# An order of its own for the last attention turn and the tail of a decoder layer, with the last expert rows in parts and ring space asked for row by row

## The chip, the cores and the metric

The kernel runs on one core of a Trainium2 chip. Its time is the device time of one launch in microseconds (us); lower is better. The core has five engines that run side by side and meet at semaphores: TensorE (PE), VectorE (DVE), ScalarE (ACT), GpSimd (POOL) and SyncE (SP).

## The reference: one decoder layer in float32

The input is 2 x 512 tokens of width 256. Three blocks are added to the residual, each on a layer-normalised input (the third on the residual itself):

```python
x = x + attn(layernorm(x), ...)             # linear attention by exponential features, then a feed-forward with elu
x = x + xattn(layernorm(x), ctx_1024, ...)  # cross attention: 16 heads of 64, one K and V for all heads,
                                            # 1024 context rows, beside a gated feed-forward
x = x + ffn(x, ...)                         # 8 heads each choose 10 of 4096 experts
```

The last block is the one that matters here. Of each token and head, the ten best of 64 x 64 key pairs are chosen; each chosen expert has a row of `W_down` and a row of `W_up`:

```python
scores = softmax(vals, axis=-1)
h = einsum('bsd,bshkd->bshk', x, w_down)
h = gelu(h) * scores
out = einsum('bshk,bshkd->bsd', h, w_up)
```

So every token reads 80 expert rows, each 512 values wide (256 down, 256 up).

## The kernel before

The 1024 tokens are 8 tiles of 128. A tile is the unit of all work; with one token in each of the 128 partitions, "row i of a tile" below is the gather that brings each token its i-th expert, 0 to 79, ten to a group, eight groups to a tile.

A setup prepares keys and values. Then follow ten turns, written out as straight code for TensorE, ScalarE and VectorE by `turn_of(t)`. Turn t holds, in an order written by hand that is the same in all turns: the 16 cross-attention heads of tile t; the linear attention and feed-forward of tile t + 1; the choice of experts for tile t - 1; and the expert rows of groups 2 to 7 of tile t - 2 and of groups 0 and 1 of tile t - 1 (`group(t, k)` with `CARRY = 2` turns a place k in the turn into a tile and a group). What does not exist (`real`) is left out. So turn 7 is the last with attention, and turns 8 and 9, the tail, hold only expert work: the choice for tile 7, and groups 2 to 7 of tile 6 and all of tile 7.

One head h goes: scores on TensorE into bank 0 of PSUM (L1322, `scores`), maximum on VectorE (L851), exponential on ScalarE (L479), eight transposes on TensorE (L1103), a copy on ScalarE (L485), and every second head the product with the values (L1344). There is one score buffer, so the scores of head h + 1 wait for the exponential of head h.

One expert row goes: an indirect gather issued by GpSimd (L308) into one of 20 ring places (`RING`); a dot product with the token on VectorE (`dot`, L709); after ten rows a gelu on ScalarE (L439) and a product with the softmax weight on VectorE (`weights`, L719); a diagonal block of 128 x 128 for each row on ScalarE (`blocks`, L448), which is written over the place's first half; and a TensorE product of that block with the place's second half, added up in PSUM over all 80 rows (`expert_rows`, L1363). That product frees the place. `blocks` and `expert_rows` signal and wait in halves of five rows, and GpSimd asks for ring space in halves of five:

```python
if i % HALF == 0:
    pool.wait_ge(rows_used, t * NE + (g * TOPK + i + HALF))
```

`rows_used` starts at 20, so this lets a half start when the five rows 20 places back have been used.

The choice of a tile's experts (`choose`) is a sequence of 15 steps on VectorE, called by `next(steps, None)` from places in the turn: two rounds of finding the ten best values and their positions, then the arithmetic on the positions. `commit_experts(u, part)` (L833) copies the finished indices to where GpSimd reads them: part 0 the first 60 rows, part 1 the last 20. GpSimd's loop over tiles waits for part 0 at row 0 and for part 1 at row 60. `commit(u)` copies the softmax weights, after ScalarE has brought in the new token values (`next_rows`). In `turn_of` both parts are committed together, behind the dots of the old tile's group 7.

`change_tile` on ScalarE copies the finished sum out (L460) and starts the next one; SyncE stores it.

## Time and profile before

| | us |
|---|---|
| median of 3 runs | 1482.46 |
| lowest and highest run | 1480.57, 1483.85 |
| profiled execution, its own time | 1478.58 |
| span of the profiled execution | 1476.6 |

| engine | busy us | share of the span |
|---|---|---|
| TensorE | 1222.3 | 83% |
| VectorE | 971.1 | 66% |
| ScalarE | 727.3 | 49% |
| GpSimd | 642.4 | 44% |

The span runs from the first to the last instruction. Busy shares are averages over stages with different limits, so each stage is read by itself. The chain of work that ended last has GpSimd's gathers (L308) with 10% of the span and the transfers that they start with 6%.

### The profile page before, as it was taken

What the parts mean: (1) busy time and instruction counts of PE and PEld (TensorE: products, weight loads), DVE (VectorE), ACT (ScalarE), POOL (GpSimd) and SP (SyncE); (2) the same over time, 40 slices, a digit from 0 to 9 for tenths busy, and PEclk for the clock granted to TensorE, in tenths of its full rate; (3) what the DMA queues carried; (4) which work ended last, traced back from release to release, by engine and by line L of the source; (5) the groups of instructions that cost most, each with busy time, mean ns of one, the idle gap of its engine ahead of it and who ended that gap; (6) DMA issues with size and microseconds to landing.
All of it is one profiled execution on the core that took longest, in us unless ns stands there. A gap on an engine that the chain in (4) does not pass through costs nothing.

```text
span 1476.6 us, 22895 instructions
## 1 busy us (share of the span) xinstructions
PE 1222.3 (83%) x7630; PEld 895.3 (61%) x7630; DVE 971.1 (66%) x3955; ACT 727.3 (49%) x1386; POOL 642.4 (44%) x658
## 2 busy tenths in 40 slices
PE   4996888988789999999999989999999797744355
PEld 3552564674567677667866776777678574533244
DVE  5653233447876987797698769877986874475332
ACT  1223124433454765576477647765765575322212
POOL 1000000000164654575365646565654665476774
PEclk9998999998999999999999999999999999977777
DMA  9012010000164665565465645565654665475664
GB/s 354 41 37 82 0 47 0 1 12 8 30 177 136 174 193 147 160 189 157 126 178 156 171 136 167 157 184 142 171 149 138 179 178 152 122 199 157 189 199 138
DMA packets 68288, 196.88 MB, mean 133 GB/s; under 512 B 12273, under 2 KB 23889, under 8 KB 67538
## 3 DMA queue, kind: packets, MB, share of 16 engines
q0 software_dynamic: 51536, 169.06, 40.0%
q1 hardware_dynamic: 15362, 22.23, 4.3%
q10 hardware_dynamic: 1280, 4.20, 1.1%
q8 instruction: 60, 0.98, 0.3%
q14 instruction: 50, 0.41, 0.1%
HBM read 189.15 MB, written 2.10 MB: 130 GB/s over the span
## 4 chain that ended last, share of the span: by engine, by line
PE 42%; DVE 23%; POOL 11%; issue 9%; DMA 6%; ACT 6%; DVEq 2%; SPq 0%; POOLq 0%; ACTq 0%
PE ps L1074 16%; POOL region L308 10%; PE ps L1363 7%; DMA region<-in_table,experts 6%; DVE nmx L851 5%; DVE region L709 4%; PE ps L1103 4%; PE ps L1322 4%; PE ps L1097 3%; PE ps L1344 2%; ACT T L479 2%; DVEq L598 1%; DVE topi L901 1%; DVE T L893 1%; PE ps L1411 1%
## 5 line engine op out<-in xcount | busy, mean ns | idle before, releaser
L308 POOL DMA_INDIRECT region<-in_table,experts x640 | 635.8, 993 | 718.2 <-issue 472.8
L1363 PE MATMUL ps<-region 128*128 128x256 f32 x1280 | 331.9, 412 | 98.0 <-ACT region L448 98.0
L1363 PEld LDWEIGHTS ps<-region 128*128 128x128 f32 x1280 | 257.6, 207 | 181.1 <-ACT region L448 110.2
L709 DVE CUSTOM_DVE_ANT_0 region<-region,xc 128x256 f32<-128x256 f32 x640 | 240.3, 423 | 116.2 <-DMA region<-in_table,experts 112.6
L851 DVE TENSOR_REDUCE nmx<-ps 128x1 f32<-128x1024 f32 x128 | 156.5, 1223 | 100.8 <-PE ps L1322 97.9
L448 ACT ACTIVATE region<-ident,hdot 128x128 f32<-128x128 f32 x640 | 197.8, 389 | 20.4 <-DVE hdot L719 20.3
L485 ACT ACTIVATE T<-ps 128x1024 f32<-128x1024 f32 x128 | 130.2, 1018 | 137.5 <-PE ps L1103 137.3
L1103 PE MATMUL ps<-ident,T 128*128 128x128 f32 x1088 | 149.6, 283 | 45.1 <-ACT T L479 45.0
L1103 PEld LDWEIGHTS ps<-ident,T 128*128 128x128 f32 x1088 | 120.9, 144 | 103.1 <-ACT T L479 64.6
L479 ACT ACTIVATE T<-ps,nmx 128x1024 f32<-128x1024 f32 x128 | 142.5, 1113 | 75.3 <-DVE nmx L851 74.5
L1322 PE MATMUL ps<-kT,T 64*128 64x512 f32 x256 | 147.7, 658 | 30.5 <-ACT T L479 21.4
L1322 PE MATMUL ps<-kT,qT_swap 64*128 64x512 f32 x256 | 148.0, 659 | 7.2 <-ACT T L479 7.2
L1344 PE MATMUL ps<-T,vx 128*64 128x128 f32 x2048 | 127.6, 278 | 15.5 <-ACT T L485 15.4
L1344 PEld LDWEIGHTS ps<-T,vx 128*64 128x64 f32 x2048 | 112.0, 138 | 40.8 <-ACT T L485 20.5
L439 ACT ACTIVATE hdot<-hdot 128x10 f32<-128x10 f32 x64 | 13.5, 210 | 140.9 <-DVE hdot L709 140.6
L1322 PEld LDWEIGHTS ps<-kT,T 64*128 64x128 f32 x256 | 38.5, 188 | 54.4 <-ACT T L479 35.5
L1074 PE MATMUL ps<-T 128*128 128x512 f32 (+1 forms) x192 | 67.3, 499 | 3.2 <-issue 3.2
L1074 PE MATMUL ps<-xnT,region 128*128 128x128 f32 x512 | 59.6, 275 | 0.0
L1074 PEld LDWEIGHTS ps<-xnT,region 128*128 128x128 f32 x512 | 58.9, 192 | 0.4
L439 ACT ACT_TABLE_LOAD x45 | 57.7, 1283 | 0.8
L709 DVE DVE_READ_ACCUMULATOR2_ANT hdot<- 128x1 f32 x640 | 53.0, 83 | 0.0
L1322 PEld LDWEIGHTS ps<-kT,qT_swap 64*128 64x128 f32 x256 | 38.5, 188 | 18.4 <-ACT T L479 9.4
(198 smaller groups left out, 1576.0 us busy)
## 6 DMA issues: line engine op xcount, KB each, us to landing
region<-in_table,experts POOLq DMA_INDIRECT x640, 3.7
qT_swap<-T ACTq DMA_DIRECT2D x16, 256.0 KB, 3.4
w2ox<-in_ctx SPq DMA_DIRECT2D x1, 2048.0 KB, 14.0
region<-in_Wff SPq DMA_DIRECT2D x1, 2048.0 KB, 11.8
vecs<-in_vecs POOLq DMA_DIRECT2D x1, 1152.0 KB, 8.1
T<-in_x SPq DMA_DIRECT2D x1, 1024.0 KB, 5.8
region<-in_WkT SPq DMA_DIRECT2D x1, 1024.0 KB, 8.3
T<-in_Wk SPq DMA_DIRECT2D x1, 1024.0 KB, 10.2
```

What stands on the lines that cost most here:

```text
L308: pool.indirect_dma_start(rows[:, slot, :], None, a["table"], bass.IndirectOffsetOnAxis(experts[:, g * TOPK + i:g * TOPK + i + 1], 0)).the ...
L439: act.activation(glu[:, g * TOPK:(g + 1) * TOPK], hdot[:, g * TOPK:(g + 1) * TOPK], ACT.Gelu).then_inc(gelu_done, 1)
L448: ins = act.activation(rows[:, j % RING, 0:P], ident[:], ACT.Copy, scale=wgt[:, j:j + 1])
L479: act.activation(probs, ps[:, 0, :], ACT.Exp, bias=nmx[:, h:h + 1], accum_out=den[:, h:h + 1]).then_inc(p_sb, 1)
L485: act.activation(PT[h % 2], ps[:, 2, :], ACT.Copy).then_inc(pT_sb, 1)
L709: ins = dve.tensor_tensor_reduce(rows[:, slot, 0:D], rows[:, slot, 0:D], xc[:], 1.0, 0.0, ALU.mult, ALU.add, hdot[:, j:j + 1])
L851: dve.tensor_reduce(nmx[:, h:h + 1], ps[:, 0, :], AX.X, ALU.max, negate=True).then_inc(s_max, 1)
L1074: ins = pe.matmul(dst, lhsT, rhs, start=(n == 0), stop=(n == len(pairs) - 1))
L1103: ins = pe.transpose(ps[:, slot, c * P:(c + 1) * P], src[:, c * P:(c + 1) * P], ident[:])
L1322: ins = pe.matmul(ps[:, 0, n * 512:(n + 1) * 512], q[half, pair], kT[half, first + 4 * n:first + 4 * n + 4, :].rearrange("p c k -> p (c k) ...
L1344: ins = pe.matmul(pv_out[n * DH:(n + 1) * DH, pair], vx[:, t // TPB * KC + k, :], PT[n][:, k * P:(k + 1) * P], start=(k == 0), stop=(k == ...
L1363: pe.matmul(expert_sum, rows[:, slot, 0:P], rows[:, slot, D:2 * D], start=False, stop=(j == NE - 1), skip_group_check=True).then_inc(rows_ ...
```

## The change

Three things change. First, turns 0 to 6 keep `turn_of`, and what were turns 7, 8 and 9 is written out call by call for each of the three engines: the same pieces in another order, with groups named by tile and group. Second, the last group of the last tile (rows 70 to 79 of tile 7) goes in parts of 5, 3 and 2 rows, each with its own gelu, weights, blocks and products. Third, GpSimd asks for ring space before every row, in all tiles.

```diff
+LAST_PARTS = ((0, 5), (5, 8), (8, 10))
...
                         slot = (g % 2) * TOPK + i
-                        if i % HALF == 0:
-                            pool.wait_ge(rows_used, t * NE + (g * TOPK + i + HALF))
-                            pool.sem_inc(passed_pool, 1)
+                        pool.wait_ge(rows_used, t * NE + (g * TOPK + i + 1))
+                        pool.sem_inc(passed_pool, 1)
                         pool.indirect_dma_start(
...
+            def gelu_part(part):
+                first, end = LAST_PARTS[part]
+                act.wait_ge(dots, TILES * EH + part)
+                act.activation(glu[:, NE - TOPK + first:NE - TOPK + end], hdot[:, NE - TOPK + first:NE - TOPK + end],
+                               ACT.Gelu).then_inc(gelu_done, 1)
...
+            def blocks_part(part):
+                act.wait_ge(wgt_ready, TILES * EH + part)
+                first, end = LAST_PARTS[part]
+                for j in range(NE - TOPK + first, NE - TOPK + end):
+                    ins = act.activation(rows[:, j % RING, 0:P], ident[:], ACT.Copy, scale=wgt[:, j:j + 1])
+                ins.then_inc(diag_ready, 1)
...
+            def dots_part(part):
+                first, end = LAST_PARTS[part]
+                for j in range(NE - TOPK + first, NE - TOPK + end):
+                    ins = dot(TILES - 1, j)
+                if end < TOPK:
+                    ins.then_inc(dots, 1)
...
-            for t in range(TILES + 2):
+            for t in range(TILES - 1):
                 turn_of(t)
+            last = TILES - 1
+            steps, last_steps = choose(last - 1), choose(last)
...
+            def rows_part(part):
+                pe.wait_ge(diag_ready, TILES * EH * 2 - 1 + part)
+                first, end = LAST_PARTS[part]
+                for j in range(NE - TOPK + first, NE - TOPK + end):
+                    pe.matmul(expert_sum, rows[:, j % RING, 0:P], rows[:, j % RING, D:2 * D], start=False,
+                              stop=(j == NE - 1), skip_group_check=True).then_inc(rows_used, 1)
```

Three places show how instructions move. In the rows a name is the program's tensor: `experts` the committed indices, `vecs` holds the indices before the commit, `posn`, `digits` and `T` are the choosing steps' operands, `hdot` a group's dots, `nmx` a head's maximum, `region` the ring. Line numbers of the change are its own.

The first place is VectorE in the last attention turn, where tile 6's indices are committed. Before, behind the dots of tile 5's group 7 and ahead of head 10's maximum:

```order
L709 ISA hdot 128x1
L864 TENSOR_TENSOR T<-ps,T 128x512
L938 TENSOR_TENSOR T<-posn,digits 128x800
L939 TENSOR_TENSOR T<-T,topi 128x800
L941 TENSOR_REDUCE posn<-T 128x80
L943 SCALAR_TENSOR_TENSOR vecs<-posn 128x80
L833 COPY experts<-vecs 128x60
L833 COPY experts<-vecs 128x20
L851 TENSOR_REDUCE nmx<-ps 128x1
```

Now, behind head 11's maximum, with both digit passes ahead of it:

```order
L986 TENSOR_REDUCE nmx<-ps 128x1
L842 TENSOR_TENSOR hdot<-hdot,pk 128x10
L1073 TENSOR_TENSOR T<-posn,digits 128x800
L1074 TENSOR_TENSOR T<-T,topi 128x800
L1076 TENSOR_REDUCE posn<-T 128x80
L1073 TENSOR_TENSOR T<-posn,digits 128x800
L1074 TENSOR_TENSOR T<-T,topi 128x800
L1076 TENSOR_REDUCE posn<-T 128x80
L1078 SCALAR_TENSOR_TENSOR vecs<-posn 128x80
L968 COPY experts<-vecs 128x60
```

The commit of the first 60 indices now stands ahead of the last five dots of tile 5, and the commit of the last 20 behind them; both stand one maximum later than before.

The second place is VectorE in the tail, where tile 7's indices are committed. Before, the first digit pass, ten dots of tile 6's group 7 (their rows left out but for the first two), the second pass and the commit:

```order
L938 TENSOR_TENSOR T<-posn,digits 128x800
L939 TENSOR_TENSOR T<-T,topi 128x800
L941 TENSOR_REDUCE posn<-T 128x80
L709 ISA region,hdot<-region,xc 128x256
L709 ISA hdot 128x1
...
L938 TENSOR_TENSOR T<-posn,digits 128x800
L939 TENSOR_TENSOR T<-T,topi 128x800
L941 TENSOR_REDUCE posn<-T 128x80
L943 SCALAR_TENSOR_TENSOR vecs<-posn 128x80
L833 COPY experts<-vecs 128x60
L833 COPY experts<-vecs 128x20
```

Now:

```order
L1073 TENSOR_TENSOR T<-posn,digits 128x800
L1074 TENSOR_TENSOR T<-T,topi 128x800
L1076 TENSOR_REDUCE posn<-T 128x80
L842 TENSOR_TENSOR hdot<-hdot,pk 128x10
L1073 TENSOR_TENSOR T<-posn,digits 128x800
L1074 TENSOR_TENSOR T<-T,topi 128x800
L1076 TENSOR_REDUCE posn<-T 128x80
L1078 SCALAR_TENSOR_TENSOR vecs<-posn 128x80
L968 COPY experts<-vecs 128x60
L832 ISA region,hdot<-region,xc 128x256
L832 ISA hdot 128x1
```

The first 60 indices are now committed ahead of the ten dots of group 7; the last 20 follow behind them and behind `commit`. Further up, tile 7's query addition (L1010 of the change) stands behind the ten dots of tile 6's group 3, and the 30 dots of groups 4 to 6 stand between the choosing steps.

The third place is the end of ScalarE's program. Before, the last group's gelu and ten blocks, and the copy out:

```order
L439 ACTIVATE hdot<-hdot 128x10
L448 ACTIVATE region<-ident,hdot 128x128 x10
L439 ACTIVATE hdot<-hdot 128x10
L448 ACTIVATE region<-ident,hdot 128x128 x10
L460 ACTIVATE out_buf<-ps 128x256
```

Now:

```order
L438 ACTIVATE hdot<-hdot 128x10
L446 ACTIVATE region<-ident,hdot 128x128 x10
L452 ACTIVATE hdot<-hdot 128x5
L459 ACTIVATE region<-ident,hdot 128x128 x5
L452 ACTIVATE hdot<-hdot 128x3
L459 ACTIVATE region<-ident,hdot 128x128 x3
L452 ACTIVATE hdot<-hdot 128x2
L459 ACTIVATE region<-ident,hdot 128x128 x2
L471 ACTIVATE out_buf<-ps 128x256
```

The last ten rows are three groups of their own, on ScalarE as on VectorE and TensorE.

On TensorE the expert rows of the last turn stand at other heads. Of tile 5 the halves 3.1 (rows 35 to 39) and 5.1 (rows 55 to 59), which free the ring for rows 55 to 59 and 75 to 79, stand behind head 4's transposes and behind head 10's scores; of tile 6, group 2's first half stands between tile 7's query product and its score product, and its second half behind the latter. On VectorE dots stand directly ahead of the maxima of heads 2, 7, 9, 11 and 15 (with weights between at 7 and 15). In the tail a group's weights call follows its own group's dots, but for group 4 of tile 6 and group 5 of tile 7, where five dots of the next group come first; before, that was so at group 0 of tile 7.

## Rows read from the trace of the kernel before

**Rows 1.** Stretches: from:to, us; busy (instructions) PE, PEld, DVE, ACT, POOL; clock; DMA.
```profile
813.00:951.00 138.00, 128.90 (x892) 97.51 (x890) 111.04 (x475) 89.29 (x169) 79.27 (x80) 1.00 0.56 159
...
1148.00:1225.00 77.00, 65.45 (x434) 46.90 (x430) 63.12 (x327) 53.05 (x99) 47.56 (x48) 0.96 0.60 169
...
1285.90:1355.00 69.10, 31.32 (x105) 24.40 (x103) 51.43 (x314) 17.04 (x59) 45.51 (x47) 0.78 0.64 181
1355.00:1461.50 106.50, 52.33 (x160) 40.93 (x160) 35.66 (x165) 28.42 (x90) 79.52 (x80) 0.74 0.68 193
1461.50:1476.60 15.10, 6.31 (x20) 4.96 (x20) 1.47 (x7) 3.62 (x12) 0.94 (x1) 0.77 0.15 48
```

**Rows 2.** Waits from 1285 to the end, GpSimd: us in total, times, longest.
```profile
POOL region L308 <- issue: 35.9, 118, 0.3
```

**Rows 3.** GpSimd's time line: start, us; in brackets the idle time before and its releaser.
```profile
1225.40 0.94 POOL L308 DMA_INDIRECT region<-in_table,experts  x1 [8.47 <-DVE experts L833]
...
1255.91 0.94 POOL L308 DMA_INDIRECT region<-in_table,experts  x1 [5.20 <-PE ps L1363]
...
1280.95 0.95 POOL L308 DMA_INDIRECT region<-in_table,experts  x1 [12.61 <-PE ps L1363]
...
1346.19 0.95 POOL L308 DMA_INDIRECT region<-in_table,experts  x1 [0.30 <-issue]
1355.00 0.95 POOL L308 DMA_INDIRECT region<-in_table,experts  x1 [7.86 <-DVE experts L833]
...
1383.86 0.94 POOL L308 DMA_INDIRECT region<-in_table,experts  x1 [3.22 <-PE ps L1363]
...
1396.77 1.16 POOL L308 DMA_INDIRECT region<-in_table,experts  x1 [0.30 <-issue]
...
1461.49 0.95 POOL L308 DMA_INDIRECT region<-in_table,experts  x1 [0.30 <-issue]
```

**Rows 4.** The page: span; the gathers' issues with the median us to landing.
```profile
span 1476.6 us, 22895 instructions
...
region<-in_table,experts POOLq DMA_INDIRECT x640, 3.7
```

**Rows 5.** Time line of ScalarE and TensorE at the end of the kernel.
```profile
1465.90 3.03 ACT L448 ACTIVATE region<-ident,hdot 128x128 f32<-128x128 f32 x10 [0.24 <-DVE hdot L719]
1467.52 6.31 PE L1363 MATMUL ps<-region 128*128 128x256 f32 x20 [7.05 <-ACT region L448]
1473.87 0.39 ACT L460 ACTIVATE out_buf<-ps 128x256 f32<-128x256 f32 x1 [4.94 <-PE ps L1363]
```

**Rows 6.** VectorE from 1285.9 to 1354.1: stretch; groups with busy us and idle before.
```profile
1285.90:1354.10 68.20, 51.35 (x314) 0.78 0.64 184
...
L709 DVE CUSTOM_DVE_ANT_0 region<-region,xc 128x256 f32<-128x256 f32 x50 | 19.3, 425 | 14.7 <-DMA region<-in_table,experts 13.9
...
L719 DVE TENSOR_TENSOR hdot<-hdot,pk 128x10 f32<-128x10 f32 x5 | 0.8, 170 | 0.5 <-ACT hdot L439 0.3
```

**Rows 7.** VectorE's time line in the last turn: head 0's maximum, commit, head 10's maximum.
```profile
1148.52 1.23 DVE L851 TENSOR_REDUCE nmx<-ps 128x1 f32<-128x1024 f32 x1 [1.31 <-PE ps L1322]
...
1224.23 0.28 DVE L833 COPY experts<-vecs 128x60 uint32<-128x60 uint32 x2
1224.41 1.22 DVE L851 TENSOR_REDUCE nmx<-ps 128x1 f32<-128x1024 f32 x1
```

**Rows 8.** Time lines around head 10 of turn 6: VectorE, ScalarE, TensorE.
```profile
1082.69 0.43 DVE L709 CUSTOM_DVE_ANT_0 region<-region,xc 128x256 f32<-128x256 f32 x1 [1.59 <-DMA region<-in_table,experts]
...
1089.24 1.11 ACT L479 ACTIVATE T<-ps,nmx 128x1024 f32<-128x1024 f32 x1 [1.03 <-DVE nmx L851]
...
1090.50 1.09 PE L1103 MATMUL ps<-ident,T 128*128 128x128 f32 x8 [1.33 <-ACT T L479]
```

**Rows 9.** Time line around one long gather in the tail.
```profile
1341.43 0.99 DVE L939 TENSOR_TENSOR T<-T,topi 128x800 f32<-128x800 f32 x1
1341.50 1.74 POOL L308 DMA_INDIRECT region<-in_table,experts  x1 [0.30 <-issue]
```

More of the change, by code:

```diff
@@ L1064, in _ @@
             maximum(0, 0)
-            for t in range(TILES + 2):
+            for t in range(TILES - 1):
                 turn_of(t)
+            last = TILES - 1
+            steps, last_steps = choose(last - 1), choose(last)
+            weights(last - 2, 2)
+            next(steps, None)
+            next(steps, None)
+            maximum(last, 1)
+            dots_half(last - 2, 3, 0)
+            dots_half(last - 2, 3, 1)
+            maximum(last, 2)
+            next(steps, None)
+            next(steps, None)
@@ new lines, in _ @@
+            maximum(last, 3)
+            weights(last - 2, 3)
+            next(steps, None)
+            next(steps, None)
+            next(steps, None)
+            dots_half(last - 2, 4, 0)
+            maximum(last, 4)
+            dots_half(last - 2, 4, 1)
+            maximum(last, 5)
+            weights(last - 2, 4)
+            next(steps, None)
+            next(steps, None)
+            maximum(last, 6)
+            dots_half(last - 2, 5, 0)
+            dots_half(last - 2, 5, 1)
+            weights(last - 2, 5)
@@ new lines, in _ @@
+            maximum(last, 7)
+            next(steps, None)
+            next(steps, None)
+            next(steps, None)
+            maximum(last, 8)
+            dots_half(last - 2, 6, 0)
+            dots_half(last - 2, 6, 1)
+            maximum(last, 9)
+            reciprocals(last, 0)
+            maximum(last, 10)
+            normalise_heads(last, 0)
+            dots_half(last - 2, 7, 0)
+            maximum(last, 11)
+            weights(last - 2, 6)
+            next(steps, None)
+            next(steps, None)
@@ new lines, in _ @@
+            commit_experts(last - 1, 0)
+            next(steps, None)
+            dots_half(last - 2, 7, 1)
+            commit_experts(last - 1, 1)
+            weights(last - 2, 7)
+            maximum(last, 12)
+            maximum(last, 13)
+            maximum(last, 14)
+            commit(last - 1)
+            dots_half(last - 1, 0, 0)
+            dots_half(last - 1, 0, 1)
+            weights(last - 1, 0)
+            maximum(last, 15)
+            dots_half(last - 1, 1, 0)
+            dots_half(last - 1, 1, 1)
@@ new lines, in _ @@
+            dots_half(last - 1, 6, 0)
+            next(last_steps, None)
+            dots_half(last - 1, 6, 1)
+            next(last_steps, None)
+            weights(last - 1, 6)
+            next(last_steps, None)
+            commit_experts(last, 0)
+            dots_half(last - 1, 7, 0)
+            dots_half(last - 1, 7, 1)
+            next(last_steps, None)
+            weights(last - 1, 7)
+            commit(last)
+            commit_experts(last, 1)
+            dots_half(last, 0, 0)
@@ L1529, in _ @@
             scores(0, 0)
-            for t in range(TILES + 2):
+            for t in range(TILES - 1):
                 turn_of(t)
+            last = TILES - 1
+            scores(last, 1)
+            transposes(last, 0)
+            expert_rows(last - 2, 2, 0)
+            scores(last, 2)
+            transposes(last, 1)
+            feed_forward(last, 0)
+            scores(last, 3)
+            expert_rows(last - 2, 2, 1)
+            values(last, 0)
+            transposes(last, 2)
+            expert_rows(last - 2, 3, 0)
```

397 lines of the change are left out of this document (323 added, 74 removed).

## The prediction, made before the changed kernel was run

> **What bounds the kernel now.** I read the table of stretches first, then GpSimd's own time line, then the waits of single engines. The reader is to see two different regimes. Through the six steady turns TensorE is the bound; from the last attention turn on, the bound is one chain that runs through GpSimd: it issues the 640 gathers one after the other, and nothing after an expert row's gather can start before the row has landed.
>
> The stretches [rows 1] show the change of regime: from 813 to 951, one steady turn, TensorE is busy 128.9 of 138 us; in the last turn's first half 65.5 of 77 us, while in the tail (1285.9 to 1476.6) it is busy 31.3 of 69.1, 52.3 of 106.5 and 6.3 of 15.1 us. In the tail's second stretch GpSimd issues 80 gathers in 106.5 us. Its waits from 1285 on [rows 2] are for the greatest part "issue": 118 waits, 35.9 us, 0.30 each, the fixed gap between two gathers. So where GpSimd does not stand still it sets the pace. I number the token tiles 0 to 7 and the rows of a tile 0 to 79. Tile 6's first gather starts at 1225.40 and its last at 1346.19; tile 7's at 1355.00 and 1461.49 [rows 3]. Tile 7: (106.49 - 2.92) / 79 = 1.31 us a row, where 2.92 is the one long wait (3.22 less the gap of 0.30). Tile 6's two long waits, at rows 20 and 30, take 17.2 of its 120.8 us beyond the gap, and some short ones 2.2 more; the rest is 1.28 us a row.
>
> Standing still has two causes [rows 3]. At a tile's start GpSimd waits for the committed indices: 8.47 us for tile 6, 7.86 for tile 7. Inside a tile it waits for a ring place, that is for TensorE to have used the row 20 places back: 5.20, 12.61, 3.22 us. After the last gather, 1461.49, the kernel needs 15.1 us more.
>
> **The change, part by part, against the profiled span of 1476.6 us [rows 4]** (its own time is 1478.58, and the median of the three runs shown is 1482.46, 3.9 above that; I add both at the end).
>
> *Parts of 5, 3 and 2 rows at the end.* Now ScalarE builds the last ten diagonal blocks from 1465.90 on, in 3.03 us; TensorE starts when five are there (1467.52), and works 6.31 us on ten rows, 0.63 a row; the copy out starts at 1473.87 [rows 5]. Changed, only two rows are left when the last one has landed; their blocks start at the same 1465.90, since dot, gelu and weights wait for the landing alone. Two blocks take 2 x 0.30 = 0.6, so TensorE starts at 1466.6; two rows 1.3 us, end 1467.9 against 1473.8. The eight other rows are done: the part of three has its last row two gathers (2.6 us) earlier and needs 3 x 0.30 + 3 x 0.63 = 2.8 us from 1463.3 on, so TensorE is at most a tenth of a microsecond late for the last two. Gain 5.9 us; bounds 3 (if the parts queue behind each other on VectorE) and 6. The two extra gelu and weights calls lie between gathers 1.3 us apart, where both engines wait for the next row anyway.
>
> *Tile 7's indices earlier.* Now choosing tile 7's experts runs from 1285.9 to 1354.1 on VectorE: 68.2 us, of which 14.7 are waits for gathered rows, 19.3 the 50 dots (0.39 each) and 1.3 the weights with their waits [rows 6]. That leaves 32.9 us of choosing itself. It waits for rows since it stands between dots of tile 6 up to the last one, so the commit comes after row 79 of tile 6 has landed; GpSimd, which issued that row at 1346.19, resumes 8.8 us later. In the new order part 0 of the commit stands ahead of group 7's dots, and only 30 dots lie between the scores and it.
>
> Two clocks from tile 6's first gather, which I call C: the gathers need 80 x 1.28 = 102.4 us, and I add 3 for short ring waits (row 45 behind the score matmuls, row 50 behind the first choosing steps), together C + 105.4. VectorE: the new order puts tile 7's query addition behind the dots of group 3, so choosing starts at 39 x 1.28 + 3.7 (issue to landing, [rows 4]) + 0.4 + 0.7 + about 3 for the score matmuls and ScalarE's copy = C + 57.7, with 2 of the 3 us of ring waits C + 59.7; then 32.9 + 30 x 0.39 + 1.5 (five weights calls, two of which wait for a gelu) = 46.1 to the commit, and 1.2 from the commit's copy to the gather, as now from 1224.23 to 1225.40 [rows 3, 7]: C + 107. The two come out within 2 us of each other. I take 107, where it is 129.6 now (1355.0 - 1225.4). The bounds: 105 if choosing hides, 122 if ring waits stay as long as now (19.4 instead of 3).
>
> *C itself.* Now tile 6's commit starts at 1224.23, just ahead of head 10's maximum (1224.41); from head 0's at 1148.52 that is 7.6 us a head [rows 7]. In the new order the commit stands behind head 11's maximum, one more weights call and both digit passes. VectorE then has two maxima more ahead of it (1.23 each), half a microsecond of weights, and five dots fewer (1.9): 1 us net. What the order can take away is VectorE's idling, 77 - 63.1 = 13.9 us of that stretch [rows 1]. Early bound: all of it gone, 13 us earlier. Late bound: heads still cost 7.6, so head 11's maximum starts at 1232, and 1.2 for it, 0.2 for weights, 6.6 for six passes like the one of 0.99 in [rows 9] with their joins, and 1.2 to the gather give 1241, 16 us later. I take C unchanged. That asks for 6.2 us a head, which the missing next-tile work on TensorE and ScalarE should give; more I do not expect, since rows 55 to 59 and 75 to 79 of tile 5 wait for ring places that TensorE frees only behind heads 4 and 10, and their dots stand ahead of maxima.
>
> *Ring space row by row.* A place is now asked for when one row is used, not five. TensorE needs 0.63 us a row at the end of the kernel, where its granted clock averages 0.77, and the steady turns run at 1.00 [rows 1, 5]: four rows less to wait for are some 4 x 0.63 x 0.77 = 1.9 us, by which a gather that stands at the ring starts earlier, in all turns. What it is worth in a steady turn: in turn 6 VectorE waits 1.59 us for a gathered row, head 10's exponential then waits 1.03 for its maximum, and TensorE's transposes 1.33 for that [rows 8]. Six steady turns at up to 1.33 give 8 us; nothing if TensorE's order absorbs it. I take 5, near the middle of 1.03 x 6 = 6 and the losses on the way. The cost: four asks more in five rows. Row 30 of tile 7, at 1396.77, carries an ask whose place was free, and its gap is the same 0.30 as that of rows without [rows 2, 3]; so I cost an ask at nothing, hidden in that gap.
>
> *Tile 7's gathers.* The wait of 3.22 at 1383.86 is at row 20: group 0's weights stand behind the first five dots of group 1, so the ring's first places come free only after row 14 has landed. In the new order the weights follow their own group at once, and I drop the 2.9: 79 x 1.31 = 103.6.
>
> One price speaks against an uninterrupted stream. A gather at 1341.50 took 1.74 us instead of 0.95; it started 0.07 us after a VectorE pass over two SBUF operands (1341.43, 0.99 us) [rows 9]. Choosing has five such wide passes a tile, so at most 5 x 0.8 = 4 us; they are in tile 6's 1.28 a row already as they fell now, so I add nothing and keep 4 for the range. The Trainium skill, "SBUF — State Buffer", section "SBUF: two separate sides", says that GpSimd and VectorE share a pair of SBUF ports as an exclusive lock, and that descriptors for a gather are not written while VectorE holds it. The trace agrees for this gather; by the rule the sum would be at most 4 us higher, still inside my forecast.
>
> *Sum:* tile 7's first gather 1355.0 - 22.6 (129.6 to 107) - 5 = 1327.4; the last at 1327.4 + 103.6 = 1431.0; the end 9.2 later (15.1 - 5.9), 1440.2. That is 36.4 less than 1476.6; its own time 1442.2, and with the 3.9 up to the median 1446.
>
> **The rivals.**
> *Late heads.* The last turn keeps 7.6 us a head, and C comes at its late bound: 1446 + 16 = 1462. For it: in the new order dots wait for gathered rows directly ahead of maxima 2, 7, 9, 11 and 15. Against it: TensorE idles 11.5 of 77 us there [rows 1] and loses all next-tile work.
> *No idling.* C at its early bound: 1446 - 13 = 1433. Against it: tile 5's rows cannot be gathered faster than 1.28 us each, and the places for its last five come free behind head 10.
> *Asks that cost.* This one ends on the other side. If GpSimd needs longer for an ask than the gap hides, the 128 new asks of tiles 6 and 7 lengthen the stream; it decides from 36.4 / 128 = 0.28 us an ask, and at 0.35 gives 1446 + 45 = 1491. Against it: row 30 of tile 7, with a gap of 0.30 to the hundredth [rows 3].
> *The order does nothing.* Choosing ends as late as now, since it starts behind dots that wait for rows, and only the parts pay: 1482.5 - 5.9 = 1476.6. Against it: the 14.7 us of waits inside choosing are not needed for it.
>
> **How the numbers follow.** My forecast, 1438 to 1454 with 1446 as its middle, has 0.56: it takes in the bounds of the ring, the steady turns and the lock one at a time. Late heads 0.20 (1454 to 1472), no idling 0.12 (1428 to 1438), the order does nothing 0.04, asks that cost 0.08, of which 0.05 end slower and 0.03 about level. About 0.2% (3 us) is what a measurement of this kernel can tell from no change: faster 0.92, same 0.03, slower 0.05. The range of 8 in 10 runs from 1430 to 1468: it leaves out the best sixth of no idling (0.02), the worst quarter of late heads (0.05) and the last two rivals (0.12).
>
> **What would show each step.** The changed profile should show: last gather to the end near 9 us, with TensorE's last row group about 1.3 us; tile 7's first gather 105 to 110 us after tile 6's, with a wait of under 2 us ahead of it instead of 7.9; tile 6's gathers without waits over 4 us; asked rows with gaps of 0.30; steady turns shorter by 0.5 to 1 us. I am wrong if tile 6's first gather comes after 1235, if choosing starts later than 62 us behind it, or if the gap between gathers has grown.

## The result, and the profile of the changed kernel

| | before | changed |
|---|---|---|
| median, us | 1482.35 (4 runs, 1480.57 to 1483.85) | 1445.21 (4 runs, 1443.03 to 1445.89) |
| profiled execution, own time, us | 1478.58 | 1445.18 |
| its span, us | 1476.6 | 1443.4 |

The ratio is 0.9747, with a 95% interval from 0.9731 to 0.9764: about 37 us faster. Stretches of the changed kernel (columns as in [rows 1]): one steady turn, the last turn up to tile 6's first gather, the choosing for tile 7, tile 7's gathers, the end.

```profile
811.00:948.67 137.67, 130.28 (x910) 98.82 (x910) 110.48 (x475) 90.75 (x172) 78.06 (x80) 1.00 0.56 159
1144.56:1221.67 77.11, 65.71 (x441) 46.84 (x442) 63.52 (x321) 55.30 (x102) 45.51 (x47) 0.98 0.58 164
1276.96:1328.40 51.44, 25.92 (x89) 20.56 (x90) 45.74 (x288) 16.58 (x48) 38.55 (x38) 0.80 0.67 191
1328.40:1434.24 105.84, 54.64 (x173) 42.76 (x172) 36.81 (x175) 28.89 (x98) 81.47 (x80) 0.77 0.70 199
1434.24:1443.40 9.16, 4.61 (x19) 3.07 (x18) 1.81 (x10) 2.47 (x8) 1.00 (x1) 1.00 0.28 82
```

Up to tile 6's first gather the stretches look as in [rows 1]. The difference lies behind it: GpSimd issues 38 gathers in 51.4 us while choosing goes on, then 80 in 105.8. Its time line at the first and last gather of tiles 6 and 7 shows the stream without its break:

```profile
1221.67 1.11 POOL L308 DMA_INDIRECT region<-in_table,experts  x1 [4.83 <-PE ps L1623]
...
1328.36 1.07 POOL L308 DMA_INDIRECT region<-in_table,experts  x1 [0.30 <-PE ps L1623]
1329.74 0.95 POOL L308 DMA_INDIRECT region<-in_table,experts  x1 [0.30 <-issue]
...
1434.24 1.00 POOL L308 DMA_INDIRECT region<-in_table,experts  x1 [0.31 <-issue]
```

Ahead of tile 7's first gather there were 7.86 us of waiting and there is the bare gap of 0.30 now; the waits of 5.20, 12.61 and 3.22 us inside the tiles [rows 3] are gone. GpSimd's waits from 1276 to the end, in the columns of [rows 2], are now short ones for ring places and the gap; the longest is 1.5 us:

```profile
POOL region L308 <- issue: 26.0, 85, 0.5
POOL region L308 <- PE ps L1623: 11.8, 34, 1.5
```

VectorE in the last turn (heads 0, 10 and 11, and tile 6's commit), then the start of choosing for tile 7 and its commit; these answer to [rows 6, 7]:

```profile
1144.56 1.22 DVE L986 TENSOR_REDUCE nmx<-ps 128x1 f32<-128x1024 f32 x1 [1.31 <-PE ps L1583]
...
1208.88 1.22 DVE L986 TENSOR_REDUCE nmx<-ps 128x1 f32<-128x1024 f32 x1 [5.76 <-PE ps L1583]
...
1212.57 1.22 DVE L986 TENSOR_REDUCE nmx<-ps 128x1 f32<-128x1024 f32 x1
...
1220.49 0.20 DVE L968 COPY experts<-vecs 128x60 uint32<-128x60 uint32 x1
...
1280.90 2.13 DVE L1018 MAX8 top<-T 128x8 f32<-128x64 f32 x16 [3.25 <-ACT T L428]
...
1326.02 0.19 DVE L968 COPY experts<-vecs 128x60 uint32<-128x60 uint32 x1
```

Head 0 to head 10 takes 64.3 us, 6.4 a head, where it was 75.9. Choosing runs from 1280.90 to 1326.02 in 45.1 us, where it took 68.2: VectorE's group of dots inside it is 30 long instead of 50, with 0.5 us of idling instead of 14.7 [rows 6]:

```profile
L832 DVE CUSTOM_DVE_ANT_0 region<-region,xc 128x256 f32<-128x256 f32 x30 | 10.8, 419 | 0.5
```

At the end two blocks and two rows stand behind the last landing, where [rows 5] had ten:

```profile
1438.76 0.69 ACT L459 ACTIVATE region<-ident,hdot 128x128 f32<-128x128 f32 x2 [0.23 <-DVE hdot L861]
1439.50 1.13 PE L1630 MATMUL ps<-region 128*128 128x256 f32 x4 [0.56 <-ACT region L459]
1440.67 0.38 ACT L471 ACTIVATE out_buf<-ps 128x256 f32<-128x256 f32 x1 [1.22 <-PE ps L1630]
```

And around head 10 of turn 6, a steady turn, the chain of [rows 8]: VectorE's wait for a gathered row is 1.07 where it was 1.59, ScalarE no longer waits for the maximum (1.03), and the transposes wait 0.31 instead of 1.33.

```profile
1079.36 0.42 DVE L832 CUSTOM_DVE_ANT_0 region<-region,xc 128x256 f32<-128x256 f32 x1 [1.07 <-DMA region<-in_table,experts]
...
1085.44 1.11 ACT L490 ACTIVATE T<-ps,nmx 128x1024 f32<-128x1024 f32 x1
...
1086.70 1.09 PE L1364 MATMUL ps<-ident,T 128*128 128x128 f32 x8 [0.31 <-ACT T L490]
```

### The profile page after: what moved, and what is told of

Same layout as the page of the kernel before. It is cut to its first block, busy times and chain, and to the rows that moved or that the text cites. A ratio compares the mean times of both kernels' runs of the same rounds, so it can differ in the third digit from the quotient of the medians.

```text
span 1443.4 us, 23920 instructions
## 1 busy us (share of the span) xinstructions
PE 1218.5 (84%) x7630; PEld 893.1 (62%) x7630; DVE 966.7 (67%) x3957; ACT 728.2 (50%) x1388; POOL 644.0 (45%) x658
## 4 chain that ended last, share of the span: by engine, by line
PE 50%; DVE 23%; ACT 10%; issue 6%; DMA 5%; POOL 3%; DVEq 1%; SPq 0%; POOLq 0%; ACTq 0%
PE ps L1335 17%; PE ps L1623 9%; PE ps L1364 6%; PE ps L1583 6%; DVE nmx L986 5%; DVE region L832 5%; DMA region<-in_table,experts 4%; ACT T L490 3%; PE ps L1358 3%; PE ps L1605 3%; POOL region L308 3%; DVE T L1028 2%; DVE topi L1036 2%; ACT T L496 2%; ACT L490 2%
## 5 line engine op out<-in xcount | busy, mean ns | idle before, releaser
L1623 PE MATMUL ps<-region 128*128 128x256 f32 x1260 | 318.1, 405 | 75.5 <-ACT region L446 75.5
L1623 PEld LDWEIGHTS ps<-region 128*128 128x128 f32 x1260 | 248.6, 203 | 153.3 <-ACT region L446 91.8
L832 DVE CUSTOM_DVE_ANT_0 region<-region,xc 128x256 f32<-128x256 f32 x640 | 236.6, 420 | 87.1 <-DMA region<-in_table,experts 84.5
L446 ACT ACTIVATE region<-ident,hdot 128x128 f32<-128x128 f32 x630 | 194.4, 389 | 23.7 <-DVE hdot L842 23.7
L1583 PEld LDWEIGHTS ps<-kT,qT_swap 64*128 64x128 f32 x256 | 38.7, 189 | 19.7 <-ACT T L490 10.8
```

The lines of the kernel that those rows point to most:

```text
L446: ins = act.activation(rows[:, j % RING, 0:P], ident[:], ACT.Copy, scale=wgt[:, j:j + 1])
L832: ins = dve.tensor_tensor_reduce(rows[:, slot, 0:D], rows[:, slot, 0:D], xc[:], 1.0, 0.0, ALU.mult, ALU.add, hdot[:, j:j + 1])
L1583: ins = pe.matmul(ps[:, 0, n * 512:(n + 1) * 512], q[half, pair], kT[half, first + 4 * n:first + 4 * n + 4, :].rearrange("p c k -> p (c k) ...
L1623: pe.matmul(expert_sum, rows[:, slot, 0:P], rows[:, slot, D:2 * D], start=False, stop=(j == NE - 1), skip_group_check=True).then_inc(rows_ ...
```

## The experiments

The theory: in the tail the time is that of GpSimd's gather stream, and the gain is the stalls that were taken out of it, part by the order and part by the asks, plus the shorter end. The rivals: one part alone does it; an ask costs time; the early commit is not needed.

Each kernel was timed beside the kernel before on one chip, whose median was 1483.05, 1483.93, 1486.61 and 1485.64 us in the four sets (in the order below: the first four kernels, the next four, then two and two); so gains are taken from the ratios.

To compare traces I split each span at five marks: VectorE's second query addition (the end of turn 1), the seventh (the end of turn 6, where the last attention turn starts), and the first gather of tile 6, the first of tile 7 and the last of all. The first column is thus turns 2 to 6. The two additions of before and of the changed kernel, 688.3 and 681.4 us apart:

```profile
458.18 0.69 DVE L875 TENSOR_TENSOR T<-ps,bqc 128x512 f32<-128x512 f32 x1 [2.81 <-PE ps L1074]
...
1146.52 0.69 DVE L875 TENSOR_TENSOR T<-ps,bqc 128x512 f32<-128x512 f32 x1 [2.81 <-PE ps L1074]
```

```profile
461.10 0.69 DVE L1010 TENSOR_TENSOR T<-ps,bqc 128x512 f32<-128x512 f32 x1 [2.81 <-PE ps L1335]
...
1142.55 0.69 DVE L1010 TENSOR_TENSOR T<-ps,bqc 128x512 f32<-128x512 f32 x1 [2.81 <-PE ps L1335]
```

| us | five steady turns | to tile 6's first gather | to tile 7's | to the last | to the end |
|---|---|---|---|---|---|
| before | 688.3 | 78.9 | 129.6 | 106.5 | 15.1 |
| asks_alone | 680.9 | 76.9 | 126.0 | 104.4 | 16.3 |
| old_order (asks, parts) | 680.0 | 76.9 | 126.4 | 104.3 | 9.3 |
| tail_alone (asks, parts, tail) | 680.6 | 77.2 | 120.3 | 103.8 | 9.4 |
| changed | 681.4 | 79.1 | 108.1 | 104.5 | 9.2 |
| half_asks (order, parts) | 686.6 | 84.2 | 114.0 | 107.4 | 9.5 |

**asks_alone.** The kernel before, with

```diff
-                        if i % HALF == 0:
-                            pool.wait_ge(rows_used, t * NE + (g * TOPK + i + HALF))
-                            pool.sem_inc(passed_pool, 1)
+                        pool.wait_ge(rows_used, t * NE + (g * TOPK + i + 1))
+                        pool.sem_inc(passed_pool, 1)
```

> The kernel before, with ring space asked for row by row and nothing else changed. Own theory (a place that comes free four rows earlier shortens each steady turn by about a microsecond, and an ask hides in the gap of 0.30 us): the turns from 1 to 6 are 1.0 to 1.5 us shorter each, the long waits of tile 6's rows 20 and 30 each shrink by 1 to 2 us, and the time falls from 1482.4 by 4 to 8 us, to 1474 to 1478. Rival (asks cost): the gap between two gathers grows to 0.33 us or more, and at 0.05 us for each of the 128 new asks of the last two tiles the time rises by 6 us, to 1488. Rival (TensorE's order absorbs it): 1481 to 1483.

Measured: median 1466.58, ratio 0.9890 (0.9873 to 0.9907): 16 us, at least twice what any theory expected. The table shows 13.9 of it: 7.4 in the steady turns, 2.0 up to tile 6, 3.6 in tile 6, 2.1 in tile 7, less 1.2 lost at the end. The other 2 us lie in the spread of single executions: ahead of its first mark this one was 3.4 us longer than the one before (461.6 against 458.2). The unstalled distance of two gathers (the mean from start to start, stalled pairs over 1.7 us left out) is 1.283 and 1.309 us in tiles 6 and 7, as before (1.278 and 1.311): an ask costs nothing there. GpSimd's longer waits of tile 6 and its wait at tile 7's start:

```profile
1248.16 0.94 POOL L307 DMA_INDIRECT region<-in_table,experts  x1 [3.55 <-PE ps L1362]
1270.46 0.95 POOL L307 DMA_INDIRECT region<-in_table,experts  x1 [9.74 <-PE ps L1362]
1279.31 0.95 POOL L307 DMA_INDIRECT region<-in_table,experts  x1 [2.91 <-PE ps L1362]
1345.41 0.94 POOL L307 DMA_INDIRECT region<-in_table,experts  x1 [7.78 <-DVE experts L832]
```

Rows 20 and 30 wait 1.7 and 2.9 us less than in [rows 3], row 35 now waits too; the commit's wait is untouched.

**half_asks.** The changed kernel with the same diff the other way round.

> The changed kernel with ring space asked for in halves of five again; order and parts stay. Own theory: the steady turns lose what the row-by-row asks gave, about 4 us at the start of the last turn, and a few ring waits in the tail come back at 1 to 2 us each: 1449 to 1453 against 1445.2. Rival (asks cost): the mean distance of two unstalled gathers in tiles 6 and 7 falls from 1.31 and 1.32 us to 1.28 and 1.31 as before, which gives back 3 us, and the time is 1442 to 1447. Rival (the larger distance comes from VectorE's denser passes): the distance stays at 1.31 and 1.32 with half asks.

Measured: 1469.16, ratio 0.9911 (0.9895 to 0.9927), against 0.9747 with row-by-row asks: they are worth 24 us under the new order, nearly five times my 5. The table shows 19.4 of it: 5.2 in the steady turns, 5.1 up to tile 6, 5.9 in tile 6, 2.9 in tile 7, 0.3 at the end. The distances are 1.293 and 1.316 us; the changed kernel's two profiles have 1.309 and 1.323, and 1.296 and 1.313. So tile 6's rows became slightly dearer than the 1.278 of before with the order already, and the asks add nothing clear of the spread between executions; that VectorE's denser work is the cause was not tested. The time line of GpSimd shows what half asks do to the uninterrupted stream:

```profile
1222.97 0.94 POOL L309 DMA_INDIRECT region<-in_table,experts  x1 [7.25 <-PE ps L1624]
1234.36 0.94 POOL L309 DMA_INDIRECT region<-in_table,experts  x1 [4.59 <-PE ps L1624]
...
1288.84 0.94 POOL L309 DMA_INDIRECT region<-in_table,experts  x1 [2.35 <-PE ps L1624]
1304.63 0.94 POOL L309 DMA_INDIRECT region<-in_table,experts  x1 [3.33 <-PE ps L1624]
1321.21 0.99 POOL L309 DMA_INDIRECT region<-in_table,experts  x1 [3.87 <-PE ps L1624]
1444.03 0.94 POOL L309 DMA_INDIRECT region<-in_table,experts  x1 [3.83 <-PE ps L1624]
```

Rows 40, 50 and 60 of tile 6 and row 70 of tile 7 stand at the ring again. In the last turn tile 5's rows come late to dots that stand directly ahead of maxima: up to head 7 VectorE waits 5.8 us for gathered rows instead of 1.3, head 7's maximum is 49.1 us behind head 0's where it is 44.3 in the changed kernel, and tile 6's first gather 5.1 us later. That is the rival of late heads, with a third of its 16 us; the asks keep it away.

**old_order.** The kernel before with asks and parts (at the end of turn 9):

```diff
                 blocks(*group(t, 5), 1)
+                if t == TILES + 1:
+                    for part in range(3):
+                        gelu_part(part)
+                        blocks_part(part)
```

and the same on VectorE and TensorE.

> The kernel before with row-by-row asks and with the last group in parts of 5, 3 and 2 rows, but in the old order throughout. Own theory: asks and parts give 5 and 5.9 us, the order the other 26: 1482.4 - 10.9 = 1471.5, within 1469 to 1475; tile 7's first gather still comes 125 to 130 us after tile 6's, and the last gather to the end takes 9.2 us. Rival (the order does nothing, asks and parts give all): 1445 to 1448.

Measured: 1460.84, ratio 0.9855 (0.9833 to 0.9876), 21.5 us, 11 more than expected. The parts did what they should, 9.3 us at the end where asks_alone has 16.3, and 5.7 between the medians of these two; the miss is again the asks. What is left to the order is the 0.9855 - 0.9747 of the ratios, 16 us, not 26.

**tail_alone.** The changed kernel, but with turn 7 left in `turn_of`:

```diff
-            for t in range(TILES - 1):
+            for t in range(TILES):
                 turn_of(t)
...
+            last_steps = choose(last)
             weights(last - 1, 2)
             dots_half(last - 1, 3, 0)
```

> The changed kernel, but the last attention turn in the order of all other turns; only what follows it (tile 6 from group 2 or 3 on, tile 7) stands in the new order. Choosing tile 7 still starts some 60 us after tile 6's first gather, as in both kernels. Theory A (both matter: the old turn uses tile 6's first ten rows so late that its rows 20 and 30 wait for ring places, 17.2 us before, some 4 us less with row-by-row asks): tile 7's first gather comes 116 to 120 us after tile 6's, and the time is 1453 to 1459. Theory B (the early commit of tile 7's indices does all of it, the ring waits lie beside choosing): 107 us after it, and 1444 to 1448.

Measured: 1455.55, ratio 0.9814 (0.9793 to 0.9835); tile 7's first gather comes 120.3 us after tile 6's. Theory A holds, with 0.3 us more than its range between the tiles. Tile 7's indices are there in time (the last line: no wait), but rows 20, 30 and 35 of tile 6 still wait 15 us for the ring, since the old turn uses tile 6's first rows late:

```profile
1249.02 0.94 POOL L308 DMA_INDIRECT region<-in_table,experts  x1 [3.54 <-PE ps L1497]
1271.32 0.94 POOL L308 DMA_INDIRECT region<-in_table,experts  x1 [9.74 <-PE ps L1497]
1280.16 0.94 POOL L308 DMA_INDIRECT region<-in_table,experts  x1 [2.89 <-PE ps L1497]
...
1340.52 0.95 POOL L308 DMA_INDIRECT region<-in_table,experts  x1 [0.30 <-PE ps L1497]
```

So of the order's 16 us the tail has 6 (0.9855 to 0.9814) and the last turn 10: by the table 12.2 less in tile 6, 1.9 more ahead of it. Which of the pieces moved in the last turn gives how much of the 10 was not parted.

**changed_again.** Unedited.

> The changed kernel once more, unedited, so that the three kernels run beside it have it on the same chip: 1443 to 1447. Turn 0, which was 2.7 us longer in its first profile than in the kernel before, should vary from run to run by as much, whatever the kernel.

Measured: 1443.55, ratio 0.9731 (0.9708 to 0.9754). The stretch meant by turn 0 is turn 1: it lies between the first query addition, which ends turn 0, and the second. It took 124.8 us here, 127.3 in the changed kernel's first profile, 124.6 in the kernel before and from 124.6 to 127.3 in the rest: it varies from run to run and is no effect of the change.

**late_commit.**

```diff
-            commit_experts(last, 0)
             dots_half(last - 1, 7, 0)
             dots_half(last - 1, 7, 1)
+            commit_experts(last, 0)
```

> The changed kernel with tile 7's first 60 indices committed behind the dots of tile 6's group 7 instead of ahead of them. Own theory (GpSimd then waits until row 79 has landed, 3.7 us after its issue, and its dot, 0.4, the copy and 1.2 to the gather are done): a wait of 4 to 6 us ahead of tile 7's first gather where there is 0.30 now, and 1449 to 1452. Rival (the early commit is not needed, as the ring or choosing binds anyway): 1444 to 1447.

Measured: 1448.68, 5.1 us above changed_again beside it, ratio 0.9763 (0.9741 to 0.9786). VectorE's copy and GpSimd's gather behind it:

```profile
1333.12 0.19 DVE L968 COPY experts<-vecs 128x60 uint32<-128x60 uint32 x1
1334.30 0.94 POOL L308 DMA_INDIRECT region<-in_table,experts  x1 [4.23 <-DVE experts L968]
```

The wait is back, and copy to gather is 1.18 us; tile 6's first gather to tile 7's takes 111.5 us instead of 107.7. The early commit is needed.

**four_asks.**

```diff
+                        for _ in range(4):
-                        pool.wait_ge(rows_used, t * NE + (g * TOPK + i + 1))
-                        pool.sem_inc(passed_pool, 1)
+                            pool.wait_ge(rows_used, t * NE + (g * TOPK + i + 1))
+                            pool.sem_inc(passed_pool, 1)
```

> The changed kernel with every ask for ring space made four times in a row, so that 480 satisfied asks more stand between the 160 gathers of the last two tiles. Own theory (a satisfied ask is hidden in the gap of 0.30 us): gap and time stay, 1443 to 1447. Rival (an ask costs something that the gap does not hide): at 0.03 us an ask the gap is 0.39 and the time 1459, at 0.06 us 1474.

Measured: 1446.81, ratio 0.9753 (0.9730 to 0.9775). Tiles 6 and 7 take 106.7 and 103.8 us as in changed_again (106.4 and 103.8), with gaps of 0.30. The median is 3.3 us above changed_again: the intervals of the ratios overlap, but each of its five runs (1445.71 to 1448.05) is above each of the other's (1440.59 to 1444.68). The trace shows 2.1 of it in the five steady turns (682.9 against 680.8). Three asks more cost something where GpSimd comes out of a wait: from the commit of tile 6 to its first gather 1.49 us instead of 1.18, 0.10 an ask, and the same at tiles 2 to 5.

```profile
1222.53 0.19 DVE L969 COPY experts<-vecs 128x60 uint32<-128x60 uint32 x1
1224.02 1.15 POOL L309 DMA_INDIRECT region<-in_table,experts  x1 [5.14 <-PE ps L1624]
```

**places_earlier.** TensorE frees the ring for tile 5's last rows earlier:

```diff
             scores(last, 9)
+            expert_rows(last - 2, 5, 1)
             reciprocals(last, 0)
             transposes(last, 9)
             scores(last, 10)
-            expert_rows(last - 2, 5, 1)
...
             attended(last, 0)
-            scores(last, 12)
             expert_rows(last - 2, 6, 0)
+            scores(last, 12)
```

> The changed kernel with two groups of TensorE's expert rows moved ahead in the last attention turn: tile 5's rows 55 to 59 ahead of the reciprocals' transposes instead of behind head 10's scores, and rows 60 to 64 ahead of head 12's scores instead of behind them. Own theory (late ring places hold back tile 5's last rows by 6.5 us and tile 6's first by 4.8, and TensorE stands idle ahead of the reciprocals): the 6.5 us wait falls under 1 us, head 10's maximum comes 1 to 3 us earlier, since TensorE no longer idles into its half clock there, tile 6's first gather moves 2 to 4 us ahead and everything behind it too: 1441 to 1444. Rival (choosing binds): tile 6's first gather moves ahead, but tile 7's waits for its indices, which come when the heads let them: 1444 to 1446. Rival (the rows delay the heads): head 10's maximum comes later by the 2.4 us of the five rows, and the time is 1447 to 1449.

Measured: 1444.04, ratio 0.9734 (0.9711 to 0.9757), no difference from changed_again. My theory fell. The wait of row 75 is gone, head 10 comes 0.6 us earlier, and then tile 6 waits longer at its start:

```profile
1221.71 0.19 DVE L968 COPY experts<-vecs 128x60 uint32<-128x60 uint32 x1
1222.89 1.11 POOL L308 DMA_INDIRECT region<-in_table,experts  x1 [11.18 <-PE ps L1623]
```

The gather stands 1.18 us behind the commit's copy, as in the changed kernel (1220.49 to 1221.67) and in late_commit, where the profile names VectorE. In the changed kernel TensorE's group that frees row 0's place starts at 1220.14, so commit and place tied there. Counted from the start of the last turn, the place comes 2.2 us earlier here (75.4 instead of 77.6 us) and the commit 0.7 (77.2 instead of 77.9), and the gather 0.7. I had read the 4.83 us as a wait for the ring alone, since TensorE is the releaser that the profile names; here it names TensorE again, for a wait that the commit ended.

**digits_earlier.** On top of that, both digit passes and the commit ahead of head 10's maximum:

```diff
             reciprocals(last, 0)
+            next(steps, None)
+            next(steps, None)
+            commit_experts(last - 1, 0)
             maximum(last, 10)
+            weights(last - 2, 6)
             normalise_heads(last, 0)
             dots_half(last - 2, 7, 0)
             maximum(last, 11)
-            weights(last - 2, 6)
-            next(steps, None)
-            next(steps, None)
-            commit_experts(last - 1, 0)
```

with the gelu ahead of head 9's copy and rows 60 to 64 behind head 11's scores.

> The kernel with the two earlier groups of expert rows, and in the last attention turn also both digit passes of tile 6's choice and the commit of its first 60 indices ahead of head 10's maximum instead of behind head 11's, the gelu and the rows 60 to 64 of tile 5 earlier to match. VectorE stood idle for about 5 us ahead of that maximum, and the commit bound tile 6's first gather in the run before. Own theory (the commit binds): tile 6's first gather comes 70 to 75 us after tile 6's query addition instead of 78.4, heads 12 to 15 come 2 to 5 us earlier, since 6.4 us of passes now fill idle time, and the time is 1437 to 1441. Rival (the heads bind tile 7's indices): tile 6's first gather moves ahead, the heads do not, and tile 7's first gather waits for its indices: 1442 to 1445. Rival (the ring binds): rows 20 and 25 of tile 6 wait for places by what the first gather gained: 1442 to 1445.

Measured: 1447.46, ratio 0.9736 (0.9714 to 0.9759): no gain. The ring's rival is the nearer one; tile 7's first gather has the bare gap of 0.30 and does not wait for its indices. Tile 6's first gather comes 73.7 us after the query addition instead of 78.4, and the ring takes it back:

```profile
1207.37 0.19 DVE L968 COPY experts<-vecs 128x60 uint32<-128x60 uint32 x1
1214.03 0.94 POOL L308 DMA_INDIRECT region<-in_table,experts  x1 [5.87 <-PE ps L1623]
1224.64 0.94 POOL L308 DMA_INDIRECT region<-in_table,experts  x1 [4.42 <-PE ps L1623]
1233.67 0.94 POOL L308 DMA_INDIRECT region<-in_table,experts  x1 [3.09 <-PE ps L1623]
1242.28 0.94 POOL L308 DMA_INDIRECT region<-in_table,experts  x1 [2.67 <-PE ps L1623]
```

The commit is 6.7 us ahead of the first gather, so here the ring does bind, at rows 0, 5, 10 and 15 instead of the rows 20 and 25 that I had named. The passes delayed head 10's maximum by 1.6 us and head 12's by 4.0 against places_earlier, and with the heads the places that come free behind them. Commit, ring and heads lie within a few microseconds of each other in the changed kernel; moving one only shows the next.

**digits_parts.** The same with

```diff
-LAST_PARTS = ((0, 5), (5, 8), (8, 10))
+LAST_PARTS = ((0, 5), (5, 8), (8, 9), (9, 10))
```

and the fourth part's calls.

> The same, and the last group in parts of 5, 3, 1 and 1 rows instead of 5, 3 and 2. Own theory (one row less behind the last landing, 0.3 us of a block and 0.6 of its product): last gather to the end 8.3 us instead of 9.2, and 0.9 us less than its neighbour. Rival (the gelu, weights and block of the row before are still under way when the last dot ends): no change, 9.2 us.

Measured: 1446.82, ratio 0.9736 (0.9715 to 0.9758); last gather to the end 8.7 us instead of 9.2, about half of the gain that was expected and below what the times can tell apart.

**row_asks_late.** GpSimd's loop in two: half asks for tiles 0 to 4, then

```diff
-            with pool.Fori(0, TILES) as t:
+            with pool.Fori(0, TILES - 3) as t:
...
+            with pool.Fori(TILES - 3, TILES) as t:
```

> The changed kernel with ring space asked for in halves of five for tiles 0 to 4, and row by row for tiles 5 to 7 alone. It parts the 24 us that row-by-row asks were worth under the new order (1469.2 with half asks, 1445.2 without). Theory A (most of it falls in the last turn and the tail, where every late place is a late gather of the chain that sets the end; the steady turns hold 1.2 us each): the turns 1 to 4 are 137 to 138 us as before, and the time is 1449 to 1452. Theory B (the steady turns hold it, the tail only hands it on): 1463 to 1469.

Measured: 1452.88, ratio 0.9779 (0.9762 to 0.9796); the five steady turns take 687.4 us, tile 6 to tile 7 107.8. Theory A, a microsecond above its range: of the 24 us of the asks some 6 belong to the steady turns, and the rest to the last three tiles.

**undivided.** The changed kernel with the three parts' calls replaced by the whole group's.

> The changed kernel with the last ten rows in one group, as before. Theory A (only the last landing's own work counts, 5.9 us less with parts): 15.1 us from the last gather to the end, and 1450 to 1452. Theory B (the parts queue behind each other on VectorE and ScalarE): 12 to 13 us, and 1447 to 1449.

Measured: 1453.60, ratio 0.9781 (0.9766 to 0.9797). Theory A, and more: 16.3 us from the last gather to the end, 7.2 above the changed kernel. TensorE's last group, and the stretch in the columns of [rows 1]:

```profile
1439.87 7.39 PE L1617 MATMUL ps<-region 128*128 128x256 f32 x20 [8.45 <-ACT region L446]
```

```profile
1433.67:1450.00 16.33, 7.39 (x20) 5.70 (x20) 1.72 (x9) 3.62 (x12) 1.06 (x1) 0.69 0.16 49
```

## Why the prediction came out right, and which of its terms did not

**The total** was 1446; 1445.2 was measured. By the marks of the table the changed kernel is 36.1 us shorter than before behind turn 1; the predicted sum was 36.4. Stretch by stretch the terms are right within 2 us, and their misses (1.9 more in the steady turns, 0.2, 1.1 and 0.9 less up to tile 6, in tile 6 and in tile 7) cancel by luck. Cause by cause they are not right, as the asks show.

**The end** (5.9 less): 15.1 to 9.2 us, as worked out. The parts do not queue behind each other. undivided and asks_alone put their worth at 7, since there the end without parts takes 16.3 us, 1.2 more than before; about 1 us of that is in TensorE's last ten rows, 7.39 and 7.28 us instead of 6.31.

**Tile 7's indices** (22.6 less from tile 6's first gather to tile 7's): 129.6 to 108.1, 21.5 less. Choosing started 59.2 us behind the first gather (predicted 59.7) and took 45.1 (46.1). The two clocks met as predicted, but the other way round. I had the indices last, at 107 against 105.4; the gathers came last, at 108.1: tile 7's first gather has no wait, and its commit was there 2.5 us earlier than it needed (1326.02 + 1.18 against 1329.74, so the indices allowed 105.5). But I gave all of it to the order. asks_alone has 3.6 of it, and half_asks, with the whole order, still needs 114.0.

**C itself** (unchanged, between 13 less and 16 more): 78.9 to 79.1 us from the start of the last turn. Two effects cancel, which I did not see, so this term came out by luck: in the old order the asks bring it 2.0 us earlier, and with them the new last turn brings it 1.9 to 2.2 later (against tail_alone and old_order). Without row-by-row asks the new last turn brings it 5.3 later (half_asks). The commit stands two maxima later, as the prediction has it, and not one as said ahead of it; and dots stand directly ahead of the maxima of heads 4 and 5 too, beside those that are named. Of the 13.9 us of VectorE's idling that the order could take away, it took little: 77.1 - 63.5 = 13.6 us are left, 5.76 of them ahead of head 10's maximum.

**Ring space row by row** (5, in the steady turns alone) is the term that was mis-sized. Five steady turns gave 6.9 by the trace, 1.4 each where 0.5 to 1 was named, with the mechanism of [rows 8]: the transposes wait 1.02 us less for head 10, and over the five turns VectorE's waits for gathered rows fall from 19.7 to 5.8 us and those of the transposes for the exponentials from 24.5 to 20.1. But the asks are worth 16 us alone and 24 with the order. The step that failed is the sentence that a gather at the ring starts 1.9 us earlier "in all turns", which I then priced only where TensorE is the bound. In the last turn and the tail GpSimd's stream sets the time, and there the ring waits lengthen the time itself; the same waits that I put down to the order (short ring waits of 3 us in tile 6, no wait in tile 7) are short only with row-by-row asks, as half_asks shows by rows 40, 50, 60 and 70. Alone the asks give 16, order and parts alone 13; together 37. The total was right since the sum was drawn up for both together, and gave the order what needs both.

**Tile 7's gathers** (2.9 less): 2.0 less, 104.5 us. The wait of row 20 went, as predicted; asks_alone shrinks it too, with the old place of the weights, to 0.50 us and one of 1.33 at row 23. The unstalled distance was 1.323 us in this execution, which is the missing microsecond; in changed_again it was 1.313.

**Asks cost nothing**: confirmed inside the stream by four_asks, to the hundredth of the gap. The 0.10 us an ask out of a wait was not foreseen; the change adds an ask to four rows of five where four_asks adds three to every row, so of its 3.3 us some 0.9 would be the change's own (an estimate, by the number of asks), too little to see in the sum.

**The lock** (nothing): a gather that starts during one of VectorE's wide passes over two SBUF operands takes longer, as in [rows 9]. In tile 6 three gathers that started 0.07 to 0.14 us into such a pass took 1.67, 1.69 and 1.74 us; this is the last:

```profile
1323.56 0.99 DVE L1074 TENSOR_TENSOR T<-T,topi 128x800 f32<-128x800 f32 x1
1323.63 1.74 POOL L308 DMA_INDIRECT region<-in_table,experts  x1 [0.30 <-issue]
```

That is 2.25 us over three of 0.95, within the 4 kept for the range. But only one gather of tile 6 fell so before, so they were not all in its 1.28 a row, and some 1.5 us of the term were new. Each of the three gathers ended 0.82 or 0.83 us after the pass beside it had ended, and one of tile 5 that started 0.30 us into a pass (1214.09) took 1.50 and ended 0.82 behind it too. The Trainium skill, "SBUF — State Buffer", section "SBUF: two separate sides", describes the port pair that GpSimd and VectorE share as an exclusive lock that one instruction holds to its end, and counts a VectorE operation with two SBUF inputs among its holders against a GpSimd operation that reads SBUF. A gather is one, as it reads its indices from the tile `experts`, and the trace agrees, with the gathers' ends tied to the end of the pass and not to their own start.

## What to carry to other kernels

Where a stage is bound by a stream of transfers into a ring, ask for each place by itself and price the waits at the ring there by themselves, however little the same waits cost in stages with another bound (here some 6 of 24 us). Price two edits that act on the same stall together and one at a time, since here 16 and 13 us alone became 37. When a wait has two conditions, compare its end with both events, and move both, before you believe the releaser that the profile names.

## What the runs showed of the hardware beyond that

TensorE's clock at the end went with what the engine had done before. With the last group in parts it stood idle for 1.92, 1.23 and 0.56 us ahead of the three parts; the granted clock of the last 9.2 us is 1.00, the full 2.4 GHz, and five rows take 2.42 us. In undivided TensorE stood idle for 8.45 us; the clock is then 0.50, or 1.2 GHz, from 1439.87 to 1443.87 and 1.00 again from 1445.87, and ten rows take 7.39 us. Before, 7.05 us of idling were followed by 0.50 for 2 us and by 1.00 from 1471.52, and ten rows took 6.31 [rows 5]. So parts at the end paid twice here: fewer rows behind the last landing, and a clock that had not fallen ahead of them.

The record of a gather ends long before its row is there: the last one is shown from 1434.24 for 1.00 us, while the dot on its row starts at 1437.86, released by the transfer:

```profile
1437.86 0.42 DVE L832 CUSTOM_DVE_ANT_0 region<-region,xc 128x256 f32<-128x256 f32 x1 [0.90 <-DMA region<-in_table,experts]
```

The Trainium skill, "Perfetto Trace Analysis", section "DMA Instruction — SWDGE (GPSIMD)", says that such a record ends when the descriptors (the list of what to move) are written and not when the data has moved. This trace agrees with the second half, by 2.6 us from the record's end to the dot; when the descriptors were written no row here shows.
